# Output stores from one DMA queue or from two, in a pairwise bilinear product

**Profile.** How to read it: one execution, slowest core, us unless ns; L and a number is a source line. 1 busy time by engine, 2 the same in 40 slices (tenths; PEclk the granted TensorE clock), 3 DMA queues, 4 the chain that set the end, 5 groups by cost and what they waited for, 6 DMA issues and landing times.

```text
span 768.5 us, 9248 instructions
## 1 busy us (share of the span) xinstructions
PE 630.3 (82%) x3392; PEld 398.1 (52%) x3392; DVE 581.0 (76%) x1152; ACT 174.3 (23%) x481; POOL 253.4 (33%) x358
## 2 busy tenths in 40 slices
PE   6999799888799696988788968699796889879750
PEld 3666466555465454665455545455554556546430
DVE  4999697768779586877778868689596887869760
ACT  2222222112222122221122212122121222212210
POOL 1444333224333233322333414243232333324330
PEclk9999999989989898999999989899898999989995
DMA  9999999999999999999999999999999999999992
GB/s 357 418 432 426 430 431 424 429 431 425 430 426 427 426 426 427 433 425 422 429 426 428 428 424 426 428 432 422 427 422 424 427 428 426 427 419 408 429 424 100
DMA packets 24957, 319.89 MB, mean 416 GB/s; under 512 B 2768, under 2 KB 2768, under 8 KB 8272
## 3 DMA queue, kind: packets, MB, share of 16 engines
q1 hardware_dynamic: 20736, 296.89, 91.1%
q10 hardware_dynamic: 4176, 22.42, 7.0%
HBM read 29.88 MB, written 289.41 MB: 415 GB/s over the span
## 4 chain that ended last, share of the span: by engine, by line
DMA 53%; PE 33%; POOL 6%; DVE 2%; ACT 1%; issue 1%; SPq 0%; POOLq 0%; ACTq 0%; DVEq 0%
DMA out_dram<-pool_sb 52%; PE unit L262 30%; POOL pool_sb L242 6%; PE unit L251 3%; DVE out_sb L337 2%; ACT pool_sb L218 1%; DMA x_sb<-x_dram 1%; SPq L161 0%; POOLq L103 0%; SPq L159 0%; ACTq L214 0%; DVEq L333 0%
## 5 line engine op out<-in xcount | busy, mean ns | idle before, releaser
L337 DVE TENSOR_TENSOR out_sb<-unit,x_sb 128x448 f32<-128x448 f32 (+3 forms) x1152 | 581.0, 579 | 160.8 <-PE unit L262 160.0
L262 PE MATMUL unit<-w_sb,xt_sb 64*128 64x448 f32 (+7 forms) x3008 | 573.3, 518 | 103.2 <-ACT pool_sb L218 102.9
L262 PEld LDWEIGHTS unit<-w_sb,xt_sb 64*128 64x128 f32 x3008 | 357.9, 199 | 262.8 <-ACT pool_sb L218 118.4
L242 POOL TENSOR_TENSOR pool_sb<-pool_sb,x_sb 128x256 f32<-128x256 f32 (+6 forms) x352 | 252.7, 741 | 490.2 <-ACT pool_sb L218 490.2
L218 ACT COPY pool_sb<-unit 128x256 f32<-128x256 f32 (+6 forms) x352 | 114.4, 385 | 444.4 <-PE unit L262 253.0
L194 ACT COPY xt_sb<-unit 128x384 f32<-128x384 f32 x128 | 61.5, 481 | 122.4 <-PE unit L251 122.4
L251 PEld LDWEIGHTS unit<-identity,x_sb 128*128 128x128 f32 x384 | 40.2, 142 | 80.0 <-DVE out_sb L337 67.0
L251 PE MATMUL unit<-identity,x_sb 128*128 128x128 f32 x384 | 70.2, 293 | 7.9 <-DMA x_sb<-x_dram 6.6
L194 ACT ACT_TABLE_LOAD x1 | 1.3, 1283 | 1.2 <-PEq L358 1.2
L229 POOL TENSOR_SCALAR_AFFINE_SELECT identity<-identity 128x128 f32<-128x128 f32 x1 | 0.3, 295 | 0.2 <-POOL identity L227 0.2
L227 POOL MEMSET identity<- 128x128 f32 x1 | 0.2, 205 | 0.3 <-POOLq L358 0.3
## 6 DMA issues: line engine op xcount, KB each, us to landing
out_dram<-out_sb SPq DMA_DIRECT2D x31, 2752.0 KB, 27.7
out_dram<-out_sb SPq DMA_DIRECT2D x31, 2400.0 KB, 26.6
out_dram<-out_sb SPq DMA_DIRECT2D x31, 2240.0 KB, 26.9
out_dram<-pool_sb SPq DMA_DIRECT2D x32, 1440.0 KB, 27.4
x_sb<-x_dram ACTq DMA_DIRECT2D x28, 768.0 KB, 12.4
x_sb<-x_dram SPq DMA_DIRECT2D x3, 768.0 KB, 14.1
out_dram<-out_sb SPq DMA_DIRECT2D x1, 1472.0 KB, 15.4
out_dram<-out_sb SPq DMA_DIRECT2D x1, 1440.0 KB, 13.6
```

The source lines that it names most:

```text
L242: nc.gpsimd.tensor_tensor(here, here, x_sb[buf][:, xj:xj + jn * E], ALU.mult).then_inc(pooled, 1)
L262: done = nc.tensor.matmul(unit_ps[s][:, h, 0:jn * E], xt_sb[buf][rows, m, :], w_sb[rows, col:col + jn * E], start=True, stop=True)
L337: nc.vector.tensor_tensor(out_sb[g % OUT_SLOTS][:, o:o + jn * E], unit_ps[s][:, h, 0:jn * E], x_sb[buf][:, xj:xj + jn * E], ALU.mult).then ...
```

**Starting point.**

- median of 3 runs: 770.6 us (770.43 to 770.92)
- the profiled execution's own time: 770.59 us
- its span in the profile: 768.5 us
- PE (matmul) busy: 630.3 us, 82%
- DVE busy: 581.0 us, 76%
- POOL busy: 253.4 us, 33%
- ACT busy: 174.3 us, 23%
- moved by the DMA engines: 319.89 MB, mean 416 GB/s

**Task.**

```python
# x: (4096, 24, 64) float32, W: (276, 64, 64) float32; 276 pairs of 24 fields
i_idx, j_idx = all pairs i < j
xi = x[:, i_idx, :]
xj = x[:, j_idx, :]
y = jnp.einsum('bpe,pef->bpf', xi, W) * xj
```

**Change tried.** SyncE now stores the first and the third chunk of a tile and then issues the load of x into the buffer that the tile has used. ScalarE stores the second chunk after its copies of POOL's fifth unit (of six), and POOL's chunk of a tile after its copies of the second POOL unit of the next tile; the last one after all tiles. The bytes and the buffers are the same.

```diff
--- before.py
+++ after.py
@@ -138,8 +138,6 @@
 
         block = ctx.enter_context(nc.Block())
 
-        AHEAD_LOADS = X_BUFFERS - 1
-
         def all_tiles(program):
 
             for t in range(TILES):
@@ -152,6 +150,25 @@
         def stored_before(g):
 
             return 16 * sum(stores_of(k) for k in range(g % OUT_SLOTS, g, OUT_SLOTS))
+
+        SP_CHUNKS = (0, 2)
+        ACT_CHUNK = 1
+
+        def store_chunk(eng, tile, n):
+
+            fields = CHUNKS[n]
+            slot = (tile * len(CHUNKS) + n) % OUT_SLOTS
+            for i0, i1 in FIRST_CHUNKS[n] if tile == 0 else [fields]:
+                last = max(u for u, (m, _) in enumerate(vector_units) if i0 <= 2 * m < i1)
+                eng.wait_ge(scaled, tile * SCALED + scaled_to(last))
+                o = pairs(fields[0], i0) * E
+                eng.dma_start(out_tiles[tile, :, pair_cols(i0, i1)],
+                              out_sb[slot][:, o:o + pairs(i0, i1) * E]).then_inc(stored[slot], 16)
+
+
+
+        CHUNK_STORE_AFTER = POOLS - 2
+        POOL_STORE_AFTER = 1
 
         @block.sync
         def _(sp):
@@ -165,17 +182,12 @@
                 sp.dma_start(x_sb[t][:], x_tiles[t]).then_inc(x_loaded[t], 16)
 
             def store(tile, buf, loads, first, left):
-                for n, fields in enumerate(CHUNKS):
-                    slot = (tile * len(CHUNKS) + n) % OUT_SLOTS
-                    for i0, i1 in FIRST_CHUNKS[n] if first else [fields]:
-                        last = max(u for u, (m, _) in enumerate(vector_units) if i0 <= 2 * m < i1)
-                        sp.wait_ge(scaled, tile * SCALED + scaled_to(last))
-                        o = pairs(fields[0], i0) * E
-                        sp.dma_start(out_tiles[tile, :, pair_cols(i0, i1)],
-                                     out_sb[slot][:, o:o + pairs(i0, i1) * E]).then_inc(stored[slot], 16)
-                sp.wait_ge(pooled, (tile + 1) * POOLED)
-                sp.dma_start(out_tiles[tile, :, pair_cols(*POOL_CHUNK)],
-                             pool_sb[tile % POOL_SLOTS][:]).then_inc(pool_stored[tile % POOL_SLOTS], 16)
+                for n in SP_CHUNKS:
+                    store_chunk(sp, tile, n)
+
+                if tile + X_BUFFERS < TILES:
+                    sp.wait_ge(pooled, (tile + 1) * POOLED)
+                    sp.dma_start(x_sb[buf][:], x_tiles[tile + X_BUFFERS]).then_inc(x_loaded[buf], 16)
 
             all_tiles(store)
             for n in range(OUT_SLOTS):
@@ -185,8 +197,10 @@
 
         @block.scalar
         def _(act):
-            def load_x(tile, buf):
-                act.dma_start(x_sb[buf][:], x_tiles[tile]).then_inc(x_loaded[buf], 16)
+            def store_pool(tile):
+                act.wait_ge(pooled, (tile + 1) * POOLED)
+                act.dma_start(out_tiles[tile, :, pair_cols(*POOL_CHUNK)],
+                              pool_sb[tile % POOL_SLOTS][:]).then_inc(pool_stored[tile % POOL_SLOTS], 16)
 
             def evacuate(g, k, buf, s):
                 m0, m1 = transpose_units[k]
@@ -200,11 +214,6 @@
                     act.dma_start(x_sb[0][:, 0:cut], x_tiles[0, :, 0:cut]).then_inc(x_first, 16)
                     for k in range(TRANSPOSES):
                         evacuate(0, k, 0, k)
-                elif left >= AHEAD_LOADS:
-
-                    act.wait_ge(scaled, tile * SCALED)
-                    act.wait_ge(pooled, tile * POOLED)
-                    load_x(tile + AHEAD_LOADS, (buf + AHEAD_LOADS) % X_BUFFERS)
                 for at, (kind, k) in enumerate(UNITS):
                     s = at % UNIT_BUFFERS
                     if kind == "pool":
@@ -217,10 +226,15 @@
                                 o = (pairs(POOL_CHUNK[0], i) + j0) * E
                                 nc.scalar.copy(pool_sb[tile % POOL_SLOTS][:, o:o + jn * E],
                                                unit_ps[s][:, h, 0:jn * E]).then_inc(staged, 1)
+                        if k == POOL_STORE_AFTER and not first:
+                            store_pool(tile - 1)
+                        if k == CHUNK_STORE_AFTER:
+                            store_chunk(act, tile, ACT_CHUNK)
                     elif kind == "transpose" and left:
                         evacuate(tile + 1, k, (buf + 1) % 2, s)
 
             all_tiles(tile_program)
+            store_pool(TILES - 1)
 
         @block.gpsimd
         def _(pool):
```

**Predicted.** Transfers were taken as the bound: 319.9 MB at about 427 GB/s, 749 us, plus some 4 us at the start and 15 at the end: 768 us. The change summed to 0 us; forecast 770.5 us, range 766 to 776.

**Effect.** New time over old: 1.0295, so slower.

The kernel after takes 793.73 us (median of 4 runs, 791.7 to 794.26) against 770.55 us before: ratio 1.0295, 95% interval 1.0281 to 1.0309, 23.2 us slower. The profiled execution took 793.3 us, its span is 791.4 us (before 770.59 and 768.5).

What follows compares the result with a forecast made beforehand.

Steps and rivals of the forecast that it cites:

- Compute had time to spare: Before a tile's first copy, ScalarE stands idle for 6.44 us until a POOL store has landed; transfers, not compute, bound.
- a shorter latency: POOL's store, issued at about 408.5 and wanted at 423.5, has 15 us left where its latency was 27.4 us.
- The step that failed: When ScalarE's wait for POOL's store ends, the second and third chunks (4.6 MB, 11 us) cover 7 us: no loss.
- half of the rate for each queue: In the second queue at 210 GB/s, the chunk ahead needs 11 us and POOL's store, 1.47 MB, needs 7 us.
- The rival of the prediction: POOL's store takes 17 us in the second queue: a tile 25 us, the kernel about 820 us; slower in all 0.25.

**Why the prediction was wrong.**

**The main cause.** The second chunk's store was held back behind ScalarE's fifth POOL unit, and with two queues that store was missing just when the DMA engines needed it. Moving that one store ahead by one POOL unit brought the kernel from 793.7 to 780.5 us, 13.2 of the 23.2 us lost, and took the empty time of the DMA engines in the middle of the kernel from 17.9 us in eleven stretches to 3.6 us in three. Each of the eleven begins behind a wait of VectorE and ends with the issue of the second and third chunks. In the trace of the kernel after, VectorE waits 8.7 us for a slot until 403.4 us; the finished second chunk is issued only at 410.7, since ScalarE's instructions in order stood behind the stall, and at 409 to 411 us the engines move 50 GB/s instead of some 425.

**The second cause.** The load of x went from a queue of its own into one with stores. Done alone on the kernel before, this took it from 770.3 to 776.7 us, with packets that took 9 us longer in all and nearly the same waits. The prediction didn't price it: it had taken packets of the same bytes to take the same time. Why the packets take longer is not settled. The excess stands in few packets, those of x and of POOL's store directly ahead of it in the queue: their medians stayed at 234 and 432 ns, while the means rose from 235 to 258 and from 433 to 461 ns. A denser burst of reads between stores is a guess, and no run isolates it. That this cost is also in the kernel after is read from its packet times (12 us longer); the two causes, 13.2 and 6.4 us, are not strictly additive.

**What was right.** The transfers do bound the kernel, no byte went away, and nothing was to be gained from engines already full. Compute had time to spare, and still has. POOL's store got a shorter latency, as forecast: 17.9 us instead of 27.4, though not as short as the 7 us that an even share of the rate would give its own bytes.

**The step that failed.** The prediction said that a wait for a store costs nothing, as the transfer waited for keeps the engines busy, and that after the release the second and third chunks, some 11 us of transfers (4.75 MB, where the prediction wrote 4.6), cover the 7 us until the next store. The first half holds roughly (share 1.03 while VectorE waits). The second half put the wait in the wrong place. It looked only at the wait at a tile's first POOL unit. The wait that came to dominate is VectorE's, before the third chunk, for the slot of the previous tile's first chunk: 103.9 us in 22 waits, where before there was none. At that point the third chunk isn't computed and the second, held, isn't issued, so the cover was zero chunks and not two. The bytes queued earlier had been used up by all but two or three engines.

**What it left out.** Latency was taken as one number for a store. The 16 engines' parts of a store of the first chunk land over 12.3 us before and 14.8 us after (medians), and the slot is free with the last. Splitting the stores let ScalarE's queue land early what nobody waited for yet (the second chunk in 16.4 us) and made the store that VectorE wanted later (33.9 us instead of 27.7). The Trainium skill, "DMA: Bandwidth & Descriptors", section "Queues, rings and completion order", says that each DMA engine takes turns between the queues that have work for it, a packet at a time. The trace agrees: with two queues at work, nothing held back and x on ScalarE's, 53 packets of one queue and 57 of the other were moved in 4 us. The latencies of the two kernels fit this: the queue with fewer packets lands sooner, and not the one with fewer bytes. In the kernel after that is ScalarE's, and with x on ScalarE's queue it is SyncE's. The prediction's half of the rate for each queue holds only where their packets are of one size. The longer latency by itself was cheap, though: with two queues and nothing held back the same wait totals 114.6 us and the kernel takes 778.0 us, 1.3 us more than with only x moved, which is within the spread of those runs.

**The rival of the prediction** was POOL's store: above 17 us in its new queue it was to cost up to 50 us. It landed in 17.9 us, yet with only that store issued earlier the kernel still took 792.1 us. ScalarE's waits for it mostly stayed in that run (64.8 us of 73.6), so the time alone doesn't clear it; but in both kernels no stretch of empty engines in the middle begins behind such a wait. In the kernel after ScalarE waited for it in 17 of the tiles only, 5.7 us at most.

**Where two theories each failed.** Holding back alone, with all stores on one queue, gave 782.9 us, 6.2 us above the kernel with only x moved; the two queues alone gave 1.3 us above it; both together 17 us. The loss is mostly in the combination: the late landing of the first chunk puts the stall ahead of the third chunk, and the held store leaves nothing queued behind it. With two queues, nothing held back and x moved into ScalarE's queue, the order turned round (POOL's store 28.6 us, the first chunk 15.5 us), ScalarE waited up to 16 us, and the kernel took 789.2 us although no store was held back.

**What to carry to other kernels.**

Where transfers bound a kernel, issue each store as soon as its data is ready; an issue placed in the stream of an engine that can stall is late exactly when the queues run empty, even if "two units later" looks harmless. Before splitting stores over two queues, list for each buffer when it is wanted again, and look at every wait that may become the last one, with what is already queued when it ends. A DMA share of 0.98 doesn't make queues interchangeable: with only the load of x put behind the stores, the same bytes took 0.9% longer.

**What the runs showed of the hardware.**

- One transfer's 16 semaphore steps are far from simultaneous when queues are deep: in the kernel before the fifteenth step of a store of the first chunk comes 19.7 us and the last 27.7 us after the issue; in the kernel after the fourteenth comes after 23.4 us and the last two after 33.3 and 33.9 (medians of 31 stores). I had expected all engines to run level.
- At the end of the kernel before, one engine's worth of traffic (24 to 34 GB/s from 755 to 765 us) ran on alone for over 10 us. The kernel's end is set by the latest engine and not by the mean (us; PE, PEld, DVE, ACT and POOL busy; PEclk, DMA share, GB/s):

```profile
750.00:755.00 5.00, 0.00 (x0) 0.00 (x0) 0.00 (x0) 0.00 (x0) 0.00 (x0) 0.50 0.59 248
755.00:760.00 5.00, 0.00 (x0) 0.00 (x0) 0.00 (x0) 0.00 (x0) 0.00 (x0) 0.50 0.08 34
760.00:765.00 5.00, 0.00 (x0) 0.00 (x0) 0.00 (x0) 0.00 (x0) 0.00 (x0) 0.50 0.06 24
```

- Two queues with work were served about packet for packet. With nothing held back and x on ScalarE's queue, 53 and 57 packets went in 4 us, with 1.14 and 0.63 MB. The queue with larger packets gets more of the rate.
- The time of packets depends on the mix in the queues: 756.4 us per engine before, 765.3 to 769.5 us in all seven variants, where x shares a queue with stores. With only x moved, the medians of x and of POOL's store stayed at 234 and 432 ns, and some 6% of their packets took over one and a half times as long.
